# Filter weights in two halves, cleared piece by piece; chunk 2's statistics and one final add reordered

**Profile.** One profiled execution on the slowest core, in us unless ns is written; L12 is line 12 of the kernel. 1 busy time (PEld: TensorE's weight loads), 2 busy tenths in 40 slices (PEclk: granted clock), 3 DMA queues, 4 the chain that ended last, 5 costly groups with the idle time before them and its releaser, 6 DMA issues.

```text
span 108.8 us, 3261 instructions
## 1 busy us (share of the span) xinstructions
PE 100.7 (93%) x1304; PEld 92.0 (85%) x1304; DVE 85.8 (79%) x182; ACT 66.3 (61%) x140; POOL 61.4 (56%) x104
## 2 busy tenths in 40 slices
PE   6987999799599999999999999999999997999980
PEld 6965699496398989897979999999999996999980
DVE  0669989699689989791956226999999999998960
ACT  5176179441979797979742324333699599997000
POOL 8917634497968776769783140000166439999300
PEclk9999999999999999999999999999999999999998
DMA  3898711699489889940000000000000002566895
GB/s 66 288 291 219 205 46 30 151 371 316 55 130 180 118 129 137 135 64 0 0 0 6 0 6 6 0 6 6 0 6 6 0 0 95 194 227 230 270 339 197
DMA packets 29054, 12.31 MB, mean 113 GB/s; under 512 B 19270, under 2 KB 29040, under 8 KB 29040
## 3 DMA queue, kind: packets, MB, share of 16 engines
q1 hardware_dynamic: 29040, 12.11, 45.8%
HBM read 7.78 MB, written 4.33 MB: 111 GB/s over the span
## 4 chain that ended last, share of the span: by engine, by line
PE 49%; DVE 29%; POOL 5%; issue 5%; ACT 5%; DMA 4%; SPq 1%; POOLq 0%
DVE p L608 10%; DVE x L622 9%; PE o_ps L706 6%; PE o_ps L707 6%; PE pT_ps L682 4%; PE pT_ps L690 4%; PE pT_ps L683 4%; PE xT_ps L672 4%; DMA W<-in_L_attn_W_dram 4%; POOL T L262 3%; PE xT_ps L776 3%; PE y_ps L776 3%; ACT xn L326 2%; DVE xn L525 1%; PE xT_ps L791 1%
## 5 line engine op out<-in xcount | busy, mean ns | idle before, releaser
L303 POOL TENSOR_TENSOR lo<-p,hi 128x512 fp32r<-128x512 f32 x14 | 18.0, 1300 | 18.5 <-ACT hi L435 18.5
L297 POOL TENSOR_TENSOR x<-x,ffn 128x512 f32<-128x512 f32 x16 | 20.4, 1292 | 6.7 <-ACT ffn L358 6.7
L513 DVE STREAM_TRANSPOSE p<-pT_ps 128x512 f32<-128x512 f32 x16 | 17.1, 1111 | 4.8 <-PE pT_ps L690 4.7
L326 ACT ACTIVATE xn<-x,shift,rstd 128x256 f32<-128x256 f32 x26 | 13.7, 591 | 6.3 <-POOL shift L280 6.3
L608 DVE STREAM_TRANSPOSE p<-T 128x512 f32<-128x512 f32 x16 | 16.9, 1100 | 0.0
L706 PE MATMUL o_ps<-wT,hi 128*128 128x256 f32 x64 | 16.5, 293 | 0.0
L707 PE MATMUL o_ps<-wT,lo 128*128 128x256 f32 x64 | 15.8, 283 | 0.0
L465 DVE BATCH_NORM_STATS2 stats<-x 128x6 f32<-128x256 f32 x32 | 11.2, 405 | 3.6 <-DMA x<-n_L_attn_input_data_dram 3.6
L682 PE MATMUL pT_ps<-hi,W1h 128*128 128x512 f32 x32 | 12.8, 401 | 0.9 <-ACT hi L351 0.8
L262 POOL MEMSET T<- 128x768 f32 x16 | 11.0, 739 | 3.6 <-DVE xn L525 3.6
L358 ACT ACTIVATE ffn<-o_ps,alpha 128x512 f32<-128x512 f32 x16 | 10.4, 681 | 3.8 <-PE o_ps L707 3.8
(11 more groups left out here) (103 smaller groups left out, 210.2 us busy)
## 6 DMA issues: line engine op xcount, KB each, us to landing
out_dram<-x SPq DMA_DIRECT2D x15, 256.0 KB, 2.6
x<-n_L_attn_input_data_dram SPq DMA_DIRECT2D x7, 512.0 KB, 6.4
T<-padded_taps SPq DMA_DIRECT2D x8, 256.0 KB
x<-n_L_attn_input_data_dram SPq DMA_DIRECT2D x2, 256.0 KB, 3.0
W<-in_L_attn_W_dram SPq DMA_DIRECT2D x2, 256.0 KB, 4.5
ffn<-in_L_ffn_weight_dram SPq DMA_DIRECT2D x1, 256.0 KB, 5.0
out_dram<-x SPq DMA_DIRECT2D x2, 128.0 KB, 2.2
T<-padded_taps SPq DMA_DIRECT2D x4, 56.0 KB
```

Source lines behind the costliest of these rows:

```text
L297: nc.gpsimd.tensor_tensor(at, at, ffn[u][:, :].rearrange("p (t c) -> p t c", t=2), ALU.add).then_inc(ffn_added[u], 1)
L303: nc.gpsimd.tensor_tensor(ylo[h][k % PAIRS][:, :], yT[h][:, k * N:(k + 1) * N], yhi[h][k % PAIRS][:, :].bitcast(f32), ALU.subtract).then_i ...
L326: return nc.scalar.activation(xn[j][:, t, :], x[:, k * CH + t, :], ACT.Identity, bias=shift[j][:, t:t + 1], scale=rstd[j][:, t:t + 1])
L513: V.transpose(dst.rearrange("p r b n -> p (b n) r"), pT_ps[h][:, :].rearrange("p (n i) -> p n i", i=L)[:, :, ::-1]).then_inc(p_done[h], 1)
```

**Old kernel.**

| | before |
|---|---|
| median of 3 runs | 111.36 us (110.6 to 111.37) |
| profiled execution | 110.64 us, span 108.8 us |
| granted TensorE clock | 0.997 of full |
| PE busy | 100.7 us (93%) |
| DVE busy | 85.8 us (79%) |
| ACT busy | 66.3 us (61%) |
| POOL busy | 61.4 us (56%) |
| chain that ended last | PE 49%, DVE 29%, POOL 5%, issue 5%, ACT 5%, DMA 4% |

**Computes.**

```python
xn = _layernorm(x, axis=-1)                       # x: 2 x 2048 x 256, f32
p = jnp.matmul(xn, W1) + bias1
band = depthwise_conv(p, memory_weights[1:][::-1])  # causal, 40 taps
total, band_sum = p.sum(time), windowed_sum(p, 40)
m = band + memory_weights[0] * (total - band_sum)
attn = jnp.matmul(m, W2) + bias2
ffn = jnp.einsum('bsd,od->bso', xn, ternary(weight) * alpha) + bias
x = x + attn + ffn
```

**Patch.**

`T` is loaded in two halves of 32 of its 64 groups, 24 DMAs instead of 12, each half with its own semaphore and behind its own 8 cleared pieces. GpSimd clears two pieces ahead of the Newton step of chunk 3, and the last three one by one behind the feed-forward adds of chunks 0, 1 and 2. VectorE takes the statistics of chunk 2 around `normalise_rest(1, 1)` and ahead of `to_filter_layout(0, 1)`; ScalarE takes the square root of chunk 2 between the two halves of `x_high(1)`. In the last stage the two `finish` adds of chunk 0 follow each other, and the transpose `from_filter_layout(1, 4)` comes after them.

```diff
@@ -162,7 +162,7 @@
         wabs_done, wsum_mm, delta_done = sem("wabs_done"), sem("wsum_mm"), sem("delta_done")
         wneg_done, tern_done, wT_mm, wT_done = sem("wneg_done"), sem("tern_done"), sem("wT_mm"), sem("wT_done")
         W1h_done, W1l_done, W2h_done, W2l_done = sem("W1h_done"), sem("W1l_done"), sem("W2h_done"), sem("W2l_done")
-        T_zeroed, T_loaded = sem("T_zeroed"), sem("T_loaded")
+        T_zeroed, T_loaded = sem("T_zeroed"), [sem(f"T_loaded{h}") for h in range(KH)]
         pads_done = sem("pads_done")
         stats_done, agg_done, std_done = sem("stats_done"), sem("agg_done"), sem("std_done")
         rinv_done, newt_done, newt2_done, rstd_done = sem("rinv_done"), sem("newt_done"), sem("newt2_done"), sem("rstd_done")
@@ -227,12 +227,13 @@
             for k in range(CHUNKS // 2, CHUNKS):
                 load_x(k)
             sp.wait_ge(taps_stored, 16 * Q)
-            sp.wait_ge(T_zeroed, G // GS)
-            for q in range(Q):
-                for lag, rows in enumerate((L, L, LATE)):
-                    sp.dma_start(T[q * L:q * L + rows, :, lag, q % 2, :],
-                                 bass.AP(tensor=taps_dram, offset=q * G * WROW + lag * L, ap=[[1, rows], [WROW, G], [1, L]])
-                                 ).then_inc(T_loaded, 16)
+            for h in range(KH):
+                sp.wait_ge(T_zeroed, (h + 1) * L // GS)
+                for q in range(Q):
+                    for lag, rows in enumerate((L, L, LATE)):
+                        sp.dma_start(T[q * L:q * L + rows, h * L:(h + 1) * L, lag, q % 2, :],
+                                     bass.AP(tensor=taps_dram, offset=(q * G + h * L) * WROW + lag * L,
+                                             ap=[[1, rows], [WROW, L], [1, L]])).then_inc(T_loaded[h], 16)
             sp.dma_start(W2[:, :, :], W2_in.rearrange("(h p) c -> p h c", p=P)).then_inc(W2_loaded, 16)
             sp.dma_start(perm[:, :], perm_in).then_inc(perm_loaded, 16)
 
@@ -305,12 +306,14 @@
 
             newton(2)
             pool.wait_ge(xn_first[1], 6)
-            clear_T(range(11, G // GS))
+            clear_T(range(11, 13))
             for k in range(CHUNKS):
                 if k + 3 < CHUNKS:
                     newton(k + 3)
                 for u in range(2):
                     add_ffn(k, u)
+                if 13 + k < G // GS:
+                    clear_T([13 + k])
             for h, k in HALVES:
                 if h == 0 or k >= BY_DVE:
                     y_low(h, k)
@@ -344,9 +347,9 @@
                     last = normalise_tile(k, j, t)
                 last.then_inc(xn_done, 1)
 
-            def x_high(k):
-
-                for h in range(KH):
+            def x_high(k, halves=range(KH)):
+
+                for h in halves:
                     act.wait_ge(xT_mm[h], k + 1)
                     nc.scalar.activation(hi[buf[k]][h][:, :], xT_ps[h][:, :], ACT.Copy,
                                          accum_out=xsums[:, h, k:k + 1]).then_inc(hi_done[h], 1)
@@ -388,9 +391,10 @@
                                  ACT.Copy, scale=-1.0).then_inc(pads_done, 1)
             act.wait_ge(small_loaded, 16 * 3)
             take_ffn(0, [0])
-            x_high(1)
+            x_high(1, [0])
+            root(turn(2), 0)
+            x_high(1, [1])
             take_ffn(0, [1])
-            root(turn(2), 0)
             normalise_first(2, 0)
 
             def first_phase(k):
@@ -559,12 +563,14 @@
             V.scalar_tensor_tensor(tern, w, delta[:, 0:1], wneg, ALU.is_gt, ALU.subtract).then_inc(tern_done, 1)
             invert(turn(1), 1)
             to_filter_layout(0, 0)
+            dve.wait_ge(x_loaded[2], 16)
+            tile_statistics(2, 0, range(2))
             normalise_rest(1, 1)
+            tile_statistics(2, 0, range(2, CH))
+            aggregate(2, 0, range(CH))
             to_filter_layout(0, 1)
-            statistics(2, 0)
-            x_low(1, [0])
             invert(turn(2), 0)
-            x_low(1, [1])
+            x_low(1)
             normalise_rest(2, 0)
 
             def first_phase(k, j, more=2):
@@ -649,9 +655,12 @@
             from_filter_layout(1, 3)
             for k in range(CHUNKS - 1):
                 finish(k, 0)
+                if k == 0:
+                    finish(k, 1)
                 if k + 4 < CHUNKS:
                     from_filter_layout(1, k + 4)
-                finish(k, 1)
+                if k > 0:
+                    finish(k, 1)
             finish(CHUNKS - 1, 0)
             for t in range(2):
                 dve.wait_ge(o_mm[1], 2 * CHUNKS + t)
@@ -773,6 +782,7 @@
                         pe.wait_ge(y_done, 2 * (S - 1))
                     if n == SETS // KH * SET:
                         pe.wait_ge(p_done[1], CHUNKS)
+                        pe.wait_ge(T_loaded[1], 16 * Q * LAGS)
                     tile = mm(z_ps[S % 2][r][cols, s * B * NB:(s + 1) * B * NB],
                               T[rows, g, lag, :, :].rearrange("p q j -> p (q j)"),
                               p[rows, g, :, LEAD - lag:LEAD - lag + NB], start=(lag == 0), stop=(lag == LAGS - 1),
@@ -811,7 +821,7 @@
 
             feed_forward(LATER, [0])
             pe.wait_ge(pads_done, 1)
-            pe.wait_ge(T_loaded, 16 * Q * LAGS)
+            pe.wait_ge(T_loaded[0], 16 * Q * LAGS)
             pe.wait_ge(p_done[0], CHUNKS)
             filter_tiles(0, SET)
             pe.wait_ge(xsum_done, 1)
```

**Estimate beforehand.** TensorE, busy 93% of the span, was taken to set the pace. About 2.0 us before the transposes of chunks 2 and 3 plus 0.6 us at the end made 2.6 us, giving 108.7 us, range 107.7 to 110.4.

**Effect.** Faster: a run takes 2.9% less time than it did.

The changed kernel takes 107.46 us (median of 4 runs, 107.2 to 107.83) beside 111.01 us (4 runs, 110.6 to 111.37) for the kernel before: a ratio of 0.971, 95% interval 0.967 to 0.975. The forecast was 108.7 us.

A forecast was written before the change was run, and what follows sets the result against it.

The forecast's parts named there:

- TensorE's few waits set the time: Whole kernel: TensorE, busy 93% of the span, sets the pace; its listed waits of 1.0, 1.3 and 0.6 us can be recovered.
- Chunk 2's transposes: TensorE's wait before chunk 2's transposes: with the square root moved from 18.63 to about 17.5 us, nearly all 1.0 us returns.
- Chunk 3's transposes: Behind GpSimd's Newton step: fewer clears and an earlier reciprocal start them near 27.05 instead of 29.04 us.
- The last stage: First output tile reusing a bank: the add freeing it no longer stands behind a 1.11 us transpose, so 0.6 us goes.
- The halves bring nothing by themselves: Split loads of T: no gain alone, since no wait for them shows; the second half is needed only mid filter stage.
- The way to a slower kernel, W2 arriving late: Filter stage: W2, queued behind the late second half, holds up filter results, about 113 us; slower by over 1%: 0.04.

**Why the prediction was right, and a little short.**

The main cause is that TensorE gets the normalised tiles of chunks 2 and 3 earlier, and then has no wait in the profile's list to the end. Between the start of the first normalised tile of chunk 1 and the start of the last add the profiles show 90.97 us before and 88.08 us after, 2.89 us less; 2.38 us of that are there when TensorE starts the transposes of chunk 3. Three parts share it, and each was put back alone. The time between those two points then grew by 1.19 us with the old order of chunk 2's statistics (the kernel took 108.78 us, against 107.46 us with the change), by 1.27 us with the three moved clears back in front (108.82 us), and by 0.61 us with the transpose back between the two final adds (108.3 us). They add up to 3.07 us; with all three put back the kernel takes 110.73 us, as long as before (110.62 us beside it, ratio 1.003, interval 0.999 to 1.007).

- **That TensorE's few waits set the time** was right. It is the advice of the Trainium skill, Perfetto Trace Analysis, section "Optimization Strategy", to find the gaps on the limiting engine and what releases them; this trace agrees, with three gaps of 0.6, 1.3 and 0.6 us, around which 2.89 us were gained.
- **Chunk 2's transposes, forecast as nearly 1.0 us back.** The size came out by luck, by two errors that cancel. The 1.0 us was two waits: 0.47 us before the transposes of chunk 0, which the change does not touch and which is still there (0.51 us after), and 0.56 us before chunk 2's. But the stage lost more than its listed wait: the transposes also ran drawn out, 1.37 us instead of 1.04 us, as their input came tile by tile (ScalarE's second tile ended at 21.74 us, when they had been running since 21.30 us). They end at 22.67 us before and 21.26 us after; less the 0.34 us by which the start of this execution was earlier, that is 1.07 us.
- **Chunk 3's transposes, forecast to make about 2.0 us with chunk 2's.** This is the term that was mis-sized: they start 29.04 - 26.32 = 2.72 us earlier, 2.38 us without the earlier start of the execution. VectorE's reciprocal came 1.18 us earlier on that count, not 0.9 us, and from its start to the end of the Newton step it took 1.67 us, where the forecast allowed 1.8 us. That both the clears and the reciprocal stand ahead of the Newton step, and that with two clears the reciprocal is the later, was right: GpSimd then waits 0.50 us for it. How the two gains add was not said. The statistics of chunk 2 stand ahead of the clears as well as of the reciprocal: with the new order but all five clears in front, the clears start 5.45 us after chunk 1's first normalised tile, before the change 6.59 us. So the new order moves the Newton step by about 1.2 us whichever of the two comes last, and moving three clears takes away what GpSimd was later than the reciprocal, about 1.2 us more.
- **The last stage, forecast as 0.6 us.** Right in mechanism, and in size within what can be told: 0.45 us by the two profiles, 0.61 us by putting the transpose back.
- **The halves bring nothing by themselves:** right, by the run that kept only them. What the prediction left out is that the late clears need them. With the late clears and 12 whole loads TensorE waited 1.3 us for the filter weights, and the kernel took 109.08 us, 1.6 us more. The Trainium skill, Perfetto Trace Analysis, section "DMA Optimizations", says that splitting DMAs into smaller chunks may let some of them start sooner. Here that alone gained nothing: with only the halves the first load was asked for 2.5 us sooner, and the kernel took 110.73 us. The gain came where no load started sooner: asked for at 38.16 us whole and at 38.09 us in halves, the loads went with 109.08 and 107.64 us, because TensorE starts the filter on the first half. Nor did it matter when the first half was asked for: at 21.54 us, in the changed kernel, the time was 107.46 us.
- **The way to a slower kernel, W2 arriving late:** it did not happen in the changed kernel. Where the loads were held back it did happen, ScalarE stood 4.88 us waiting for W2, and nothing was lost: in the changed kernel ScalarE stands idle in the same place for 2.56 and 2.12 us, waiting for TensorE.

The medians differ by more, 3.55 us, than the 2.89 us of the profiles. Part may be the spread of the start (14.52 to 15.46 us to the first normalised tile of chunk 1, in work that no edit touches; of the eight profiles that of the changed kernel has the earliest), and part the runs of before: in 13 later runs its median is 110.62 us, 3.2 us above the changed kernel. The forecast of 108.7 us was counted from the first median, 111.36 us. Counted from 110.62 us its gain of 2.6 us gives 108.0 us; of the 0.6 us that is left as its error, chunk 3's transposes are 0.4 us, and the rest is not explained. In microseconds the measured 107.46 us lies just below the lower end of the stated range, 107.7 us; as a ratio to the kernel before, 0.971, it lies inside (0.967 to 0.991 of 111.36 us).

**What to carry to other kernels.**

Small work that an engine does "in idle time" should stand behind, not in front of, the step that the limiting engine waits for; three memsets moved by a few instructions gave 1.27 us here. When two things hold one step, the later one sets it: three clears of 2.0 us together gave only the 1.27 us by which they were later than the reciprocal. Work that stands ahead of both, as the statistics of chunk 2 did, moves the step by its whole gain. In a list of waits, look at the number of times before putting a sum down to one place, and look for instructions that run drawn out beside the wait.

**What was not expected of the hardware.**

24 loads of half the size, of rows of 128 bytes (32 f32 in the kernel's access pattern), took hardly longer to issue than 12 whole ones when both started at 38 us: 15.74 against 15.09 us on the DMA queue. And a wait of 4.88 us of ScalarE for a load, right on the way to the filter results, cost 0.03 us between chunk 1's first normalised tile and the last add.
